# Adding the causal mask in VectorE's maximum instead of with a TensorE matmul

**Profile.** How to read it: one execution, slowest core, us unless ns; L and a number is a source line. 1 busy time by engine, 2 the same in 40 slices (tenths; PEclk the granted TensorE clock), 3 DMA queues, 4 the chain that set the end, 5 groups by cost and what they waited for, 6 DMA issues and landing times.

```text
span 931.5 us, 15983 instructions
## 1 busy us (share of the span) xinstructions
PE 853.5 (92%) x4432; PEld 514.4 (55%) x4432; DVE 655.7 (70%) x1268; ACT 544.5 (58%) x1071; POOL 206.7 (22%) x291
## 2 busy tenths in 40 slices
PE   2658999999999999999999999888699999999997
PEld 1335555455555455454555554356577677676675
DVE  2999887387785577683778872146877777777776
ACT  2302766766576767576667668633355555655653
POOL 7362020102111001201010101176702212112112
PEclk9769999999999999999999999979599999999999
DMA  4000000000000000000000000032000000000001
GB/s 98 1 0 1 1 1 2 1 1 2 3 2 1 1 1 1 4 1 1 2 1 1 1 1 1 1 117 70 23 1 1 0 0 0 0 0 0 0 0 45
DMA packets 15048, 9.06 MB, mean 10 GB/s; under 512 B 4128, under 2 KB 14848, under 8 KB 14976
## 3 DMA queue, kind: packets, MB, share of 16 engines
q1 hardware_dynamic: 12768, 7.39, 2.9%
q10 hardware_dynamic: 2208, 0.80, 0.4%
HBM read 7.14 MB, written 1.05 MB: 9 GB/s over the span
## 4 chain that ended last, share of the span: by engine, by line
PE 77%; DVE 10%; issue 6%; ACT 4%; POOL 1%; DMA 1%; DVEq 1%; SPq 0%; ACTq 0%; POOLq 0%
PE ps L1022 15%; PE ps L970 14%; PE ps L1009 9%; PE ps L1135 8%; PE ps L1012 6%; PE ps L1104 5%; PE ps L1106 5%; PE ps L1105 5%; DVE mpart L762 3%; PE ps L996 3%; PE ps L1013 2%; PE ps L1062 2%; ACT probs L610 2%; PE ps L1125 2%; ACT kz L599 1%
## 5 line engine op out<-in xcount | busy, mean ns | idle before, releaser
L762 DVE TENSOR_REDUCE mpart<-ps 128x1 f32<-128x512 f32 (+3 forms) x640 | 355.1, 605 | 84.5 <-PE ps L1009 43.1
L610 ACT ACTIVATE probs<-ps 128x512 f32<-128x512 f32 (+3 forms) x640 | 302.3, 542 | 146.0 <-PE ps L1022 144.4
L1022 PE MATMUL ps<-qmT,kz 128*128 128x512 f32 (+3 forms) x640 | 245.2, 408 | 15.0 <-ACT probs L610 7.8
L1022 PEld LDWEIGHTS ps<-qmT,kz 128*128 128x128 f32 x640 | 118.3, 191 | 86.0 <-ACT probs L610 69.4
L1009 PE MATMUL ps<-kz,qT 128*128 128x512 f32 x384 | 161.8, 426 | 2.2 <-DVE mpart L762 0.7
L970 PE MATMUL ps<-probs,vg 128*32 128x512 f32 (+3 forms) x1280 | 149.9, 541 | 1.3 <-ACT probs L610 1.1
L471 POOL TENSOR_SCALAR_AFFINE_SELECT probs<-probs 128x512 f32<-128x512 f32 x64 | 40.6, 635 | 351.0 <-ACT probs L610 351.0
L1009 PEld LDWEIGHTS ps<-kz,qT 128*128 128x128 f32 x384 | 72.1, 188 | 70.1 <-DVE mpart L762 60.2
L900 DVE TENSOR_TENSOR h_lo<-hexp,h_hi 128x512 fp32r<-128x512 f32 (+1 forms) x108 | 89.1, 828 | 26.5 <-ACT h_hi L639 26.5
L651 ACT ACTIVATE gate<-ps 128x512 f32<-128x512 f32 (+1 forms) x108 | 63.8, 594 | 61.1 <-PE ps L1106 61.1
L917 DVE TENSOR_TENSOR hexp<-gate,ps 128x512 f32<-128x512 f32 (+1 forms) x108 | 74.2, 687 | 34.9 <-PE ps L1106 20.2
(11 more groups left out here) (141 smaller groups left out, 885.3 us busy)
## 6 DMA issues: line engine op xcount, KB each, us to landing
wgu<-in_L_ffn_Wg SPq DMA_DIRECT2D x9, 176.0 KB, 2.3
wgu<-in_L_ffn_Wu SPq DMA_DIRECT2D x9, 176.0 KB, 2.5
wdn<-in_L_ffn_Wd SPq DMA_DIRECT2D x9, 128.0 KB, 2.5
x_in<-in_L_attn_x SPq DMA_DIRECT2D x4, 256.0 KB, 4.4
out<-attn SPq DMA_DIRECT2D x4, 256.0 KB, 2.5
w_sb<-in_L_attn_W ACTq DMA_DIRECT2D x2, 256.0 KB, 4.9
wdn<-in_L_ffn_Wd SPq DMA_DIRECT2D x9, 48.0 KB, 2.6
wqkv_sb<-in_L_attn_Wqkv ACTq DMA_DIRECT2D x1, 192.0 KB, 3.4
```

The lines of the kernel that those rows point to most:

```text
L610: act.activation(probs[k % NPS][:, h, off:W], sT[BANK[k * G + h]][:, 0:W - off], ACT.Exp, scale=SCALE).then_inc(exp_done, 1)
L762: v.tensor_reduce(out=mpart[s % 2][:, i, h, c:c + 1], in_=smax[BANK[MAXIMA.index(args)]][:, 0:width], axis=AX, op=ALU.max).then_inc(mx_fre ...
L1022: pe.matmul(sT[BANK[k]][:, 0:W - off], kz[:, h, b * P:(b + 1) * P], qmT[QM[s]][:, off:W], start=True, stop=True).then_inc(st_full, 1)
```

**Timings so far.**

| | before |
|---|---|
| median of 3 runs | 935.38 us (934.43 to 935.39) |
| span of the profiled execution | 931.5 us |
| TensorE matmuls, busy | 853.5 us (92%) |
| VectorE, busy | 655.7 us (70%) |
| ScalarE, busy | 544.5 us (58%) |
| GpSimd, busy | 206.7 us (22%) |
| 40 to 590 us, most of the attention: TensorE, VectorE, ScalarE busy | 518, 399, 354 us of 550 |

**Reference program.**

```python
scores = jnp.einsum('bhqd,bhkd->bhqk', q, k) / math.sqrt(hd)
causal = jnp.triu(jnp.ones((S, S), dtype=bool), k=1)
scores = jnp.where(causal[None, None], -jnp.inf, scores)
attn = jax.nn.softmax(scores, axis=-1)
attn_out = jnp.einsum('bhqk,bhkd->bhqd', attn, v)
```

**Patch.** The triangle becomes an fp32 tile `cmask` of 512 columns, zero but in its last 128. The matmul with the mask is gone. VectorE's reduction on the diagonal becomes one instruction that adds the last `width` columns of `cmask` to the bank, writes the sum to a scratch tile in SBUF, and accumulates its maximum. As two scratch tiles alternate, it first waits for the maximum before the last, and each of its two waits is followed by a semaphore increment. Blocks off the diagonal keep their reduction.

```diff
-        identb = sb("identb", [P, P], BF16)
-        maskb = sb("maskb", [P, P], BF16)
+        cmask = sb("cmask", [P, W])
+        masked_scores = [sb(f"masked_scores{n}", [P, W]) for n in range(2)]
...
-            pool.affine_select(out=maskb[:], in_=maskb[:], compare_op=ALU.is_ge, fill=NEG, base=0,
+            pool.affine_select(out=cmask[:, W - P:W], in_=cmask[:, W - P:W], compare_op=ALU.is_ge, fill=NEG, base=0,
                                pattern=[[-1, P]], channel_multiplier=1).then_inc(consts, 1)
...
                         v.wait_ge(mx_full, count(n, "U"))
-                        v.tensor_reduce(out=mpart[s % 2][:, i, h, c:c + 1], in_=smax[BANK[MAXIMA.index(args)]][:, 0:width],
-                                        axis=AX, op=ALU.max).then_inc(mx_free, 1)
+                        bank = smax[BANK[MAXIMA.index(args)]]
+                        if c < s:
+                            v.tensor_reduce(out=mpart[s % 2][:, i, h, c:c + 1], in_=bank,
+                                            axis=AX, op=ALU.max).then_inc(mx_free, 1)
+                        else:
+                            v.sem_inc(passed, 1)
+                            if MAXIMA.index(args) > 1 or nxt:
+                                v.wait_ge(mx_free, count(n, "U", -1))
+                                v.sem_inc(passed, 1)
+                            v.tensor_tensor_reduce(out=masked_scores[MAXIMA.index(args) % 2][:, 0:width], in0=bank[:, 0:width], in1=cmask[:, W - width:W],
+                                                   scale=1.0, scalar=NEG, op0=ALU.add, op1=ALU.max,
+                                                   accum_out=mpart[s % 2][:, i, h, c:c + 1]).then_inc(mx_free, 1)
...
                             wide = (i + 1) * P
-                            pe.matmul(bank[:, 0:wide], q, kz[:, h, c * W:c * W + wide], start=True, stop=False)
-                            pe.matmul(bank[:, wide - P:wide], identb[:], maskb[:], start=False, stop=True).then_inc(mx_full, 1)
+                            pe.matmul(bank[:, 0:wide], q, kz[:, h, c * W:c * W + wide], start=True, stop=True).then_inc(mx_full, 1)
```

More of the change, by code:

```diff
@@ L411, in _ @@
             pool.memset(ident[:], 0.0).then_inc(consts, 1)
[L412 to L417, removed]
-            pool.affine_select(out=maskb[:], in_=maskb[:], compare_op=ALU.is_ge, fill=NEG, base=0,
+            pool.memset(cmask[:], 0.0).then_inc(consts, 1)
+            pool.wait_ge(consts, 3)
+            pool.affine_select(out=ident[:], in_=ident[:], compare_op=ALU.not_equal, fill=1.0, base=0,
+                               pattern=[[-1, P]], channel_multiplier=1).then_inc(consts, 1)
+            pool.affine_select(out=cmask[:, W - P:W], in_=cmask[:, W - P:W], compare_op=ALU.is_ge, fill=NEG, base=0,
                                pattern=[[-1, P]], channel_multiplier=1).then_inc(consts, 1)
@@ L472, in attention @@
                                            pattern=[[0, G], [1, P]], channel_multiplier=-1).then_inc(masked, 1)
-            pool.wait_ge(consts, 14)
+            pool.wait_ge(consts, 12)
             pool.wait_ge(ld_c, 16 * 4)
@@ L935, in _ @@
                 pe.sem_inc(c, 1)
-            pe.wait_ge(consts, 8)
+            pe.wait_ge(consts, 6)
             pe.wait_ge(ld_w, 16 * 10)
```

**Forecast.** TensorE was taken to bound the kernel during the first pass's maxima; of at most 31 us saved there, VectorE takes back part, leaving 17 us: 918 us predicted, from 902 to 944 us.

**Effect.** Run time went up by 0.68%.

The changed kernel takes 940.48 us (median of 6 runs, 938.93 to 941.97) against 934.42 us before (6 runs). The ratio is 1.0068, with a 95% interval of 1.0046 to 1.0089: it is slower by about 6 us. The profiled execution takes 940.25 us with a span of 938.4 us.

What follows compares the result with a forecast made beforehand.

Steps and rivals of the forecast that it cites:

- That the busier engine sets the length of the stretch: At 200.8 to 211.0 us, TensorE falls to 8.3 us, VectorE rises to 8.0 to 9.1 us; they end about level.
- 0.17 us of room for each maximum: VectorE's idle time at 200.8 to 211.0 us, (10.20 - 7.47) / 16, for each diagonal maximum.
- That TensorE bounds the stretch, busy 10.20 of 10.20 us: First-pass maxima, 200.8 to 211.0 us: TensorE bounds the kernel, busy 10.20 of 10.20 us, VectorE 7.47 us.
- That the mask costs TensorE 0.12 us a maximum, 31 us at most: On 256 diagonal maxima, a masked pair's period is 0.59 us against 0.47 us unmasked; removal saves at most 31 us.
- That the second input costs no extra pass: On VectorE, a two-input elementwise instruction takes 687 ns for 512 columns, a plain reduction 684 ns; the add needs no pass.
- That start, accumulated output and semaphore instructions cost 0.03 to 0.10 us a maximum: On VectorE's diagonal maxima, accumulated output, longer start and two extra semaphore instructions add 0.03 to 0.10 us each.
- The strongest way to the other side: VectorE's fused instruction costs 0.25 us over the reduction, losing 256 x 0.08 us: about 956 us; slower by over 0.2%: 0.22.

**Why the prediction failed.**

The prediction was 918 us and faster; the kernel became slower, 940.5 us against 934.4 us, inside the stated range but on its other side.

**Main cause.** Taking the mask matmul away does free time, but VectorE's new way of taking the maximum costs more. With the mask matmul removed and the plain reduction kept (no mask at all in the first pass) the kernel took 919.3 us, 14.2 us below the kernel before. With the changed kernel's two semaphore increments and its second wait put in front of that plain reduction it took 929.9 us, 9.3 us more by the ratios. The fused instruction and its accumulator read in place of the plain reduction bring the changed kernel's time, another 11.2 us. The sum is -14.2 + 9.3 + 11.2 = +6.3 us; each term is known to 3 to 4 us. The terms belong to this order. With TensorE's work kept in full by a matmul of zeros, VectorE's side cost 15.1 us and not 20.6 us. The waits of TensorE's weight loads for VectorE's maxima rise at every step: 87.3 us before, 97.4 us without the mask, where part of what TensorE saved turned into waiting, 107.2 us with the waits and increments, 116.6 us in the changed kernel.

**That the busier engine sets the length of the stretch, so that VectorE has 0.17 us of room for each maximum and only what exceeds it counts: the step that failed.** The prediction took a stretch of 10.20 us with 16 diagonal maxima, let TensorE fall to 8.3 us and VectorE rise to 8.0 to 9.1 us there, and counted on a stretch of about that length. In the changed kernel VectorE was busy 7.74 us and TensorE had lost its 16 matmuls, and such a stretch still took 10.20 us, for both engines waited in turn: the weight loads of TensorE's score matmuls waited 4.3 us for VectorE's maxima there, against 2.5 us before. VectorE is idle because it waits for scores, and TensorE is then idle because it waits for a bank; the two hand three banks back and forth, and most of what is added to either lies in that round. The test was to put a matmul of zeros back on TensorE and keep the fused maximum: 950.4 us, 15.1 us above the kernel before. That is 15.1 us / 256 = 0.06 us a maximum at the end, where by the prediction the first 0.17 us a maximum were free.

**That TensorE bounds the stretch, busy 10.20 of 10.20 us: misleading.** Records of matmuls overlap. In that very stretch of the kernel before TensorE's weight loads waited 2.5 us for VectorE's maxima. In the kernel without the mask matmul TensorE shows as busy just as fully, 10.20 of 10.20 us in a like stretch, while its weight loads wait 3.1 us for VectorE.

**That the mask costs TensorE 0.12 us a maximum, 31 us at most: right as a bound, too large as a gain.** The removal gave 14.2 us, 0.055 us a maximum. From one matmul of the second pass to the next, with the score matmul of a 512-column diagonal maximum between them, it took 0.59 us with the mask matmul, and 0.59 us without it where VectorE's reductions, one each 0.60 us, set the pace.

**That the second input costs no extra pass: right.** The fused instruction took 689 ns for 512 columns and 291 ns for 128, the reduction 684 and 289 ns.

**That start, accumulated output and semaphore instructions cost 0.03 to 0.10 us a maximum: a guess without a row, right as busy time and blind to the delay.** VectorE's busy time rose by 8.5 us over 256 maxima, 0.03 us each. The larger cost is time in which VectorE is not busy. Behind a block of value matmuls VectorE began a 512-column maximum 0.80 us after the matmul's start, against 0.60 us in the kernel before and 0.53 us with the mask matmul gone; 0.24 us of the last difference appears with the second wait and the two increments alone. In the loop over the schedule narrow fused maxima followed each other every 0.42 us, where plain reductions with the same waits and increments took 0.34 us. With one wait and one increment fewer, the fused sum going back into its own bank, the 128-column ones came 0.35 us apart and the kernel took 932.6 us.

**The strongest way to the other side, 0.25 us more on VectorE and 956 us: the right engine, by the wrong way.** VectorE's busy time in the stretch grew by 0.02 us a maximum and never came near filling it. The loss came all the same, 20.6 us for 256 maxima or 0.08 us each, against 14.2 us gained.

**What it left out: TensorE's clock, and a stretch without room.** In two of the loop's three passes through the last diagonal blocks the changed kernel's clock fell, in the first of them to 0.54 after TensorE had been busy 3.47 of 4.20 us; those passes took 16.2 us, against 14.9 us in the pass that kept full clock. That is some 2.6 us of one execution, inside the 11.2 us above; without the mask matmul and with the plain reduction the clock held there. Ahead of the loop the first pass runs alone and VectorE was busy 14.47 of 14.60 us before the change. The way from the end of its first super-block to the end of its second (each a reduction of `mpart`) took 14.7 us before (70.89 to 85.58 us) and 16.9 us after (69.99 to 86.88 us), and there too the clock was lower, 0.70 against 1.00; what of these 2.2 us is the clock's and what VectorE's was not separated. The clock is not the main cause: an execution of the changed kernel with a mean clock of 0.961, as in the profiled one before, still had a span of 937.5 us against 931.5 us. How the rest of the 11.2 us divides between the accumulator read, the longer period of narrow maxima and the writing of the sums was not measured.

Fusing only the 384- and 512-column maxima gave 932.1 us, a ratio of 0.9974 to the kernel before: the wide ones bring 2.4 us, and the narrow ones lose 8.8 us (0.9974 to 1.0068).

**What to carry to other kernels.**

Where two engines pass a few buffers back and forth, the idle time of either is not simply room: much of it is the other's turn, and an instruction added to one side lengthens the round. Here 15.1 us of VectorE's cost reached the end with TensorE's work unchanged, although VectorE was idle for 2.73 of 10.20 us. Count the instructions that stand in front of the work, waits and semaphore increments of their own among them, as part of the operation; here they cost 9.3 of the 20.6 us that VectorE's side lost, while the fused instruction's own duration was about that of the one it replaced (689 against 684 ns). A matmul's period taken from one pair is a bound on what its removal gives, until the engine that reads its result has been shown to be faster than the pair without it.

**What the runs showed of the hardware.**

- Waits and increments that are instructions of their own delay the start of the work on VectorE: from 0.53 to 0.77 us behind the matmul's start once a second wait and two increments stand in front of a plain reduction, at a cost of 9.3 us over 256 maxima. The Trainium skill, "VectorE: DVE Perf Modes", section "The DRAIN you can't avoid", reports that a semaphore after each of 8 copies costs nothing extra. That concerns increments behind an operation, which no run here removes.
- The distance of narrow fused maxima depends on where they run: 0.42 us for 256 columns in the loop, 0.35 us for the same columns in the schedule ahead of it, where the counts of the waits are constants.
- The fused add and maximum runs at the reduction's speed. Writing its sums to PSUM instead of SBUF made it longer, 720 against 689 ns for 512 columns, and its accumulator read too, 141 against 83 ns. The kernel was still faster, 932.6 against 940.5 us; it had also dropped a wait and an increment, and its clock held in the last diagonal blocks.
- TensorE's clock can fall where it waits for another engine's release of a bank: the granted clock was 0.54 between 158.5 and 162.2 us of the changed kernel, and in the 4.20 us before that TensorE was busy 3.47 us and its weight loads for diagonal scores waited 2.4 us for VectorE. With the mask matmul gone and the plain reduction kept, the clock was 1.00 in the same blocks. Why one of the loop's three passes kept its clock was not found.
